# First norm's rows on ScalarE, and the experts' choice at the beginning of VectorE's slot

**Trace summary.** How to read it: one execution, slowest core, us unless ns; L and a number is a source line. 1 busy time by engine, 2 the same in 40 slices (tenths; PEclk the granted TensorE clock), 3 DMA queues, 4 the chain that set the end, 5 groups by cost and what they waited for, 6 DMA issues and landing times.

```text
span 1264.4 us, 37849 instructions
## 1 busy us (share of the span) xinstructions
PE 1163.7 (92%) x12272; PEld 966.0 (76%) x12273; DVE 884.5 (70%) x3019; ACT 582.1 (46%) x1191; POOL 442.9 (35%) x354
## 2 busy tenths in 40 slices
PE   6479999999999999993399999999999999999886
PEld 5357777777777777773288888888888888888764
DVE  6768888898989898977355666655566655566553
ACT  4246666666666666651133333333333333333332
POOL 0000005060606060626344444544444544444432
PEclk9779999999999999995599999999999999999999
DMA  8312233343434243211123223233223223223221
GB/s 272 113 56 82 88 88 89 88 90 89 91 90 92 89 91 99 52 42 27 51 44 45 44 49 50 46 50 47 45 46 50 47 49 50 45 43 50 43 32 25
DMA packets 78793, 84.65 MB, mean 67 GB/s; under 512 B 25856, under 2 KB 68928, under 8 KB 78560
## 3 DMA queue, kind: packets, MB, share of 16 engines
q1 hardware_dynamic: 51856, 52.83, 15.3%
q0 software_dynamic: 25024, 28.79, 14.6%
q10 hardware_dynamic: 1808, 1.64, 0.4%
HBM read 52.76 MB, written 30.37 MB: 66 GB/s over the span
## 4 chain that ended last, share of the span: by engine, by line
PE 42%; issue 3%; DMA 3%; DVE 2%; ACT 1%; POOL 1%; POOLq 0%; ACTq 0%; DVEq 0%
PE bY L1246 21%; PE bH L1263 19%; PE bX L1230 2%; DMA x<-xln_rows,from_id 1%; DMA out_rows<-y,to_id 1%; DVE act_hi L1333 1%; ACT act_f L1286 1%; DVE y L1345 0%; DVE act_lo L1334 0%; POOL out_rows L1195 0%; POOL x L1204 0%; POOLq L1119 0%; DVEq L1160 0%; DVE xT L1327 0%; ACTq L1286 0%
## 5 line engine op out<-in xcount | busy, mean ns | idle before, releaser
L1286 ACT ACTIVATE act_f<-bH,b 128x256 f32<-128x256 f32 (+1 forms) x472 | 190.1, 454 | 391.4 <-PE bH L1263 381.3
L1263 PE MATMUL bH<-xT,w_ffn_hi 128*128 128x256 bf16 (+1 forms) x1888 | 301.7, 266 | 5.8 <-issue 4.0
L872 POOL DMA_INDIRECT table_rows<-entry,slot_i x128 | 152.2, 1189 | 414.2 <-issue 209.1
L1195 POOL DMA_INDIRECT out_rows<-y,to_id x109 | 180.5, 1656 | 290.9 <-DVE y L1345 125.3
L1263 PE MATMUL bH<-xT,w_ffn_lo 128*128 128x256 bf16 (+1 forms) x944 | 249.7, 266 | 0.0
L1246 PE MATMUL bY<-w_ffn_hi,act_hi 128*128 x872 | 238.2, 273 | 4.1 <-DVE act_lo L1334 2.8
L1246 PE MATMUL bY<-w_ffn_hi,act_lo 128*128 x872 | 237.7, 273 | 0.0
L1246 PE MATMUL bY<-w_ffn_lo,act_hi 128*128 x872 | 237.7, 273 | 0.0
L1333 DVE CAST act_hi<-act_f 128x512 bf16<-128x512 f32 (+1 forms) x236 | 95.3, 404 | 187.4 <-ACT act_f L1286 187.1
L1263 PEld LDWEIGHTS bH<-xT,w_ffn_hi 128*128 x1888 | 174.6, 98 | 33.5 <-issue 8.3
L1334 DVE TENSOR_TENSOR act_lo<-act_f,act_hi 128x512 bf16<-128x512 f32 (+1 forms) x236 | 153.8, 652 | 8.1
(11 more groups left out here) (211 smaller groups left out, 2019.1 us busy)
## 6 DMA issues: line engine op xcount, KB each, us to landing
w_stage<-in_w_ffn SPq DMA_DIRECT2D x32, 512.0 KB, 4.5
out_rows<-h SPq DMA_DIRECT2D x32, 204.0 KB
xln_rows<-x SPq DMA_DIRECT2D x32, 204.0 KB
h<-in_txt SPq DMA_DIRECT2D x32, 154.0 KB
h_again<-in_txt SPq DMA_DIRECT2D x32, 154.0 KB
pat<-in_patches SPq DMA_DIRECT2D x12, 384.0 KB, 5.2
table_rows<-entry,slot_i POOLq DMA_INDIRECT x128, 2.9
x<-xln_rows,from_id POOLq DMA_INDIRECT x109, 2.8
```

Source lines behind the costliest of these rows:

```text
L872: nc.gpsimd.indirect_dma_start(dram["table"], bass.IndirectOffsetOnAxis(ap=slot_i[0:N, b, i:i + 1], axis=0), entry[0:N, b, i, :], None).th ...
L1195: nc.gpsimd.indirect_dma_start(dram["out"], bass.IndirectOffsetOnAxis(ap=to_id[:, k % 2, h:h + 1], axis=0), y[:, k % 2, h], None, compute_ ...
L1263: mm = nc.tensor.matmul(bH[b][:, f * TILE:f * TILE + P * row_parts(u)], lhs, xT[:, at, p, kc, 0:P * row_parts(u)], start=i == 0, stop=i == ...
L1286: ins = nc.scalar.activation(act_f[:, 2 * b + f, cols], bH[b][:, f * TILE:f * TILE + P * row_parts(u)], ACT.Gelu, bias=m.b1[:, bass.ds(e * ...
```

**Timings so far.**

| what | value |
|---|---|
| median of 3 runs | 1269.55 us (1265.14 to 1274.51) |
| the profiled execution's own time | 1266.23 us |
| its span in the profile | 1264.4 us |
| busy PE / DVE / ACT / POOL | 1163.7 / 884.5 / 582.1 / 442.9 us |
| mean granted TensorE clock | 0.963 of full speed |

**Reference program.**

```python
h = concatenate([tok(x, W), txt], axis=1)                      # 64 x 102 x 256
h = h + attn(layernorm(h), Wq, Wk, Wv, gq, gk, Wo, bo, ln_w, ln_b)
h = h + ffn(layernorm(h), Wg, W1, b1, W2, b2)

# attn: x is the row-normalised h; it is normalised once more inside
q, k = l2norm(heads(x_norm @ Wq)), l2norm(heads(x_norm @ Wk)); v = heads(x @ Wv)
modulation = sigmoid((q k^T - 0.29514) * 15) * (q . gq) * (k . gk)
out = (modulation @ v) @ Wo + bo
# ffn: logits = x @ Wg; the two best of 8 experts per row, their weights,
# each row's place in its expert's list by running counts (cumsum of the masks)
```

**Patch.** The rows x1 of the first norm are written by ScalarE (keep_x1, at the next slot's beginning, behind keep_turned(0)) as h * ln_scale + shift; VectorE writes the shift, -mean * ln_scale, over the mean. TensorE makes the first scores ahead of the transposes of x1. The choice of experts (route) runs interleaved with the gates, the row statistics and the gated values at the beginning of VectorE's slot, in every slot that chooses and has scores; before, it was interleaved with the inverse root. The chain of place stays with the inverse root. SyncE's program is as before: its wait for x1_ready stands where it stood.

```diff
@@ -514,7 +514,7 @@
         W = 2 * E
         rank_ps, count_ps = lambda n: bQK1[:, 0:PAIR * n * W], lambda n: bQK1[:, GB * W:(GB + 1) * W]
 
-        names = """x1_ready x1T_done x1T_hi x1T_lo qk_done v_done v_copied sq_ready inv_ready
+        names = """x1_shift_ready x1_ready x1T_done x1T_hi x1T_lo qk_done v_done v_copied sq_ready inv_ready
             qn_ready qkT_done qkT_ready score_done sig_ready gate_ready gate_q_ready x2_shift_ready vgate_ready
             col_done cg_ready c_ready wo_done h2_ready x2_ready xln_stored x2T_done x2T_ready lg_done
             lg_read masks_ready pos_done pos_read entry_ready w_hi_ready w_lo_ready dve_steps2
@@ -694,13 +694,13 @@
                     turn(0)
                 if has_p:
                     project_qk(0)
+                if has_a:
+                    scores(a, 0, 0)
                 if ok(1, SLOTS):
                     pe.wait_ge(q["x1_ready"], s)
                     if ok(ROUTE + 1, SLOTS):
                         pe.wait_ge(q["lg_read"], r)
                     transposes(x1, q["x1T_done"])
-                if has_a:
-                    scores(a, 0, 0)
                 if s in place_in:
                     first, n = place_in[s]
                     pe.wait_ge(q["masks_ready"], first + n)
@@ -794,6 +794,16 @@
                             act.wait_ge(q["inv_ready"], s)
                     nc.scalar.activation(qk_sq[0:N, b], bQK[b][0:N, :], ACT.Square).then_inc(q["sq_ready"], 1)
 
+                def keep_x1(b):
+                    n = s - 1
+                    if b == 0:
+                        act.wait_ge(q["x1_shift_ready"], n + 1)
+                        if late(n, 1):
+                            act.wait_ge(q["x1T_done"], n)
+                    ins = nc.scalar.activation(x1[0:N, b], h[0:N, n % 2, b], ACT.Identity, bias=mv[0:N, 0, b, 0:1], scale=ln_scale[0:N, b:b + 1])
+                    if b == PAIR - 1:
+                        ins.then_inc(q["x1_ready"], 1)
+
                 def keep_x2(b):
                     n = o - 1
                     if b == 0:
@@ -812,6 +822,9 @@
                     keep_gates(o, 1)
                 if has_a:
                     keep_turned(0)
+                if ok(1, SLOTS):
+                    keep_x1(0)
+                    keep_x1(1)
                 if has_p:
                     squares_of(0)
                 if ok(1, SLOTS):
@@ -980,33 +993,50 @@
                         yield True
                     gate_collapse(a, 0)
 
+                def gates():
+
+                    if has_a:
+                        dve.wait_ge(q["v_copied"], 2 * a + 2)
+                        st.mark(v.tensor_tensor(gate[0:N], vg[0:N, :, D:], m.gate_bias[0:N].unsqueeze(1).to_broadcast([N, PAIR, 2 * HEADS]), ALU.add))
+                        gate_added = st.n
+                    if ok(0, SLOTS):
+                        dve.wait_ge(h_loaded[s % 2], 32 * (s // 2 + 1))
+                        st.mark(v.bn_stats(stats[0:N, 0, 0], h[0:N, s % 2, 0]))
+                        yield True
+                    if has_a:
+                        dve.wait_ge(st.sem, gate_added)
+                        st.mark(v.tensor_tensor(gate[0:N], gate[0:N], was[:, NQK:NV2].rearrange("n (b h) -> n b h", b=PAIR), ALU.mult))
+                        gate_added = st.n
+                        yield True
+                    if ok(0, SLOTS):
+                        st.mark(v.bn_stats(stats[0:N, 0, 1], h[0:N, s % 2, 1]))
+                        yield True
+                    if has_a:
+                        dve.wait_ge(st.sem, gate_added)
+                        v.tensor_copy(gate_q[0:N], gate[0:N, :, 0:HEADS].unsqueeze(3).to_broadcast([N, PAIR, HEADS, HD])).then_inc(q["gate_q_ready"], 1)
+                        yield True
+                        v.tensor_tensor(gate[0:N, :, HEADS:], gate[0:N, :, HEADS:], ln_undo[0:N, a % RING].unsqueeze(2).to_broadcast([N, PAIR, HEADS]),
+                                        ALU.mult).then_inc(q["gate_ready"], 1)
+                        yield True
+                        dve.wait_ge(q["gate_ready"], a + 1)
+                        if late(a, 1):
+                            dve.wait_ge(q["col_done"], 2 * a)
+                        for b in range(PAIR):
+                            ins = v.tensor_tensor(
+                                v_pad[0:N, b, :, 0:3:2, :], vg[0:N, b, 0:D].rearrange("n (j u d) -> n j u d", u=2, d=HD),
+                                gate[0:N, b, HEADS:].rearrange("n (j u) -> n j u", u=2).unsqueeze(3).to_broadcast([N, HALF, 2, HD]), ALU.mult)
+                            if b == PAIR - 1:
+                                ins.then_inc(q["vgate_ready"], 1)
+                            yield True
+
                 if has_o:
                     gate_collapse(o, 1)
-                if has_a:
-
-                    dve.wait_ge(q["v_copied"], 2 * a + 2)
-                    st.mark(v.tensor_tensor(gate[0:N], vg[0:N, :, D:], m.gate_bias[0:N].unsqueeze(1).to_broadcast([N, PAIR, 2 * HEADS]), ALU.add))
-                if ok(0, SLOTS):
-                    dve.wait_ge(h_loaded[s % 2], 32 * (s // 2 + 1))
-                    st.mark(v.bn_stats(stats[0:N, 0, 0], h[0:N, s % 2, 0]))
-                if has_a:
-                    st.settle()
-                    st.mark(v.tensor_tensor(gate[0:N], gate[0:N], was[:, NQK:NV2].rearrange("n (b h) -> n b h", b=PAIR), ALU.mult))
-                if ok(0, SLOTS):
-                    st.mark(v.bn_stats(stats[0:N, 0, 1], h[0:N, s % 2, 1]))
-                if has_a:
-                    st.settle()
-                    v.tensor_copy(gate_q[0:N], gate[0:N, :, 0:HEADS].unsqueeze(3).to_broadcast([N, PAIR, HEADS, HD])).then_inc(q["gate_q_ready"], 1)
-                    v.tensor_tensor(gate[0:N, :, HEADS:], gate[0:N, :, HEADS:], ln_undo[0:N, a % RING].unsqueeze(2).to_broadcast([N, PAIR, HEADS]),
-                                    ALU.mult).then_inc(q["gate_ready"], 1)
-                    dve.wait_ge(q["gate_ready"], a + 1)
-                    if late(a, 1):
-                        dve.wait_ge(q["col_done"], 2 * a)
-                    for b in range(PAIR):
-                        ins = v.tensor_tensor(
-                            v_pad[0:N, b, :, 0:3:2, :], vg[0:N, b, 0:D].rearrange("n (j u d) -> n j u d", u=2, d=HD),
-                            gate[0:N, b, HEADS:].rearrange("n (j u) -> n j u", u=2).unsqueeze(3).to_broadcast([N, HALF, 2, HD]), ALU.mult)
-                    ins.then_inc(q["vgate_ready"], 1)
+                if s in choose_in and has_a:
+                    dve.wait_ge(q["lg_read"], sum(choose_in[s]))
+                    in_turn(st, route(*choose_in[s]), gates())
+                else:
+                    for _ in gates():
+                        pass
                 if ok(1, SLOTS):
                     dve.wait_ge(q["w_hi_ready"], s)
                     v.tensor_tensor(m.w_ffn_lo[:, bass.ds(s - 1, 1)].rearrange("p o c -> p (o c)"), w_stage[:, (s - 1) % 2],
@@ -1032,6 +1062,8 @@
                     sum_squares(0)
                 st.settle()
                 if ok(0, SLOTS):
+                    if late(s, 1):
+                        dve.wait_ge(q["x1_ready"], s)
                     for b in range(PAIR):
                         st.mark(v.bn_aggr(mv[0:N, 0, b], stats[0:N, 0, b]))
                 if has_o:
@@ -1055,7 +1087,7 @@
                 chains = []
                 if ok(0, SLOTS) or has_p or has_o:
                     chains.append(inverse_sqrt(nc, st, q["inv_ready"], now, squares[0:N], inv_t[0:N]))
-                if s in choose_in:
+                if s in choose_in and not has_a:
                     dve.wait_ge(q["lg_read"], sum(choose_in[s]))
                     chains.append(route(*choose_in[s]))
                 if s in place_in:
@@ -1078,6 +1110,10 @@
                 if ok(0, SLOTS):
                     st.mark(v.tensor_tensor(ln_undo[0:N, s % RING], now[:, NR2:NCOLS], squares[0:N, NR2:NCOLS], ALU.mult))
                     st.mark(v.tensor_tensor(ln_scale[0:N], now[:, NV1:NR2], now[:, NR2:NCOLS], ALU.mult))
+                if ok(0, SLOTS):
+                    st.settle()
+                    v.scalar_tensor_tensor(out=mv[0:N, 0, :, 0], in0=mv[0:N, 0, :, 0], scalar=-1.0, in1=ln_scale[0:N],
+                                           op0=ALU.mult, op1=ALU.mult).then_inc(q["x1_shift_ready"], 1)
                 if has_p:
                     normalise(0)
                 if has_r:
@@ -1086,13 +1122,6 @@
                     dve.wait_ge(q["lg_done"], r + 1)
                     at = slice(PAIR * ((k - ROUTE) % RING), PAIR * ((k - ROUTE) % RING + 1))
                     v.tensor_copy(logits[0:N, at], lg_ps[0:N, :].rearrange("n (b e) -> n b e", e=E)).then_inc(q["lg_read"], 1)
-                if ok(0, SLOTS):
-                    st.settle()
-                    if late(s, 1):
-                        dve.wait_ge(q["x1T_done"], s)
-                    for b in range(PAIR):
```

(2 more changed lines are left out.)

**Outcome.** The kernel now needs 5.0% more time.

The changed kernel takes 1342.28 us (median, 1327.02 to 1350.63), and the kernel before, measured beside it, 1274.88 us: a ratio of 1.0505, with a 95% interval of 1.0456 to 1.0555. By the medians it is slower by about 67 us. A ratio counts only the runs within 1.5% of the fastest of the same kernel, so it differs a little from the quotient of the medians.

The account below looks back on a forecast made before the run. TensorE, busy 50.00 of 50 us in attention, was taken as the bound. About 36 us of new waits, less a little back from VectorE, gave 1304 us, range 1254 to 1328; slower by over 1% had chance 0.6.

Parts of the forecast that it names:

- That relief of VectorE pays little: Attention stage: TensorE, in order and without visible gap, limits, so taking two operations (0.73 us a slot) off VectorE gains little.
- the strongest opposite case: Attention slots: VectorE's chain sets the slot and weights land in time, saving 0.58 us times 32 slots, 18.6 us: 1251 us.
- The chain from x1 to TensorE: Attention slot: later x1 delays the weights' load, ScalarE's conversion and turned operand (319.4 instead of 317.57), so TensorE's second scores wait.
- +1.2 us on some 30 slots, about 36 us: Attention slots: loss from the late weights, taken between +1.8 us a slot and +0.9 with the shortest landing.
- 5.0 us from the load's issue to its landing: Expert weights' load in a slot: issued near 311.0, it takes 5.0 us and arrives at 316.0; shortest landing 4.1.
- The moved choice of experts, counted as nothing: VectorE's slot: the choice only moves within the slot and fills gaps there, so its effect is nothing.

**Why the prediction had the way right and the size wrong.**

**The main cause.** The change moved x1, the rows of the first norm, from the end of VectorE's slot into the next slot on ScalarE. SyncE issues the load of the slot's chunk of expert weights behind its wait for x1, so the load went out some 2.5 us later, ScalarE's cast waited for it, ScalarE's in-order work behind the cast came late, and TensorE, which had been busy nearly without a gap, was held. Behind some of these holds its granted clock fell as well. That is the loss from 1274.88 to 1342.28 us. With only the chunk's load moved ahead of that wait, the changed kernel took 1263.38 us, 0.9994 of the kernel before; with only the late load put into the kernel before, the ratio was 1.0726 (1351.07 and 1362.29 us in the runs that it compares).

**That relief of VectorE pays little: right.** The prediction read TensorE's 50.00 of 50 us as the limit. With the chunk's load moved ahead, VectorE was busy for 13.8 us less in 400 us, and the time did not move; the strongest opposite case, a saving of 18.6 us down to 1251 us, did not come about.

**The chain from x1 to TensorE: right, but for one link.** The prediction put the end of x1 at 2.6 us after its old place, behind the turned keys, and the load 0.7 us behind it. In the changed kernel x1 ended at 332.94 and the load went out at 333.68, 1.7 us behind the end of the turned keys (331.98); before, it went out 0.8 us ahead of that end (308.44 and 309.22). One link was not named: TensorE was held first by its product with the values, which waits for the sigmoid (0.25 us in that slot, 2.42 us in the worst one shown), and only then by the second scores.

**+1.2 us on some 30 slots, about 36 us: this term was mis-sized.** With it the forecast was 1304 us, and at most 1328 us; the median came to 1342.28 us. In the profiled runs the 28 intervals from the fourth to the last cast of a chunk, one interval to a slot, grew by 78.7 us. For an ordinary slot the price was about right: twenty of them grew by 1.4 us each on average, 27.8 us in all. The other eight grew by 6.4 us each, 50.9 us in all, and the sum had no term for what lay in them: it took TensorE's rate as given behind a wait. In the trace, a hold of 2.42 us with TensorE busy for 0.58 us of 3 was followed by 15 us at a granted clock of 0.50. The interval with this hold took 22.22 us instead of 15.46, although the cast at its end waited for nothing. TensorE is idle for 2.03 us of it; in the 15 us at 0.50 it shows no gap, so the other 4.7 us that the interval gained are put down to the clock: more than the hold itself. In the eight intervals together TensorE's idle time grew by 13.0 us, and about 38 us are left. That the clock fell in each of the eight (0.62 to 0.76 on average) is read from the trace; that it alone makes up the 38 us was not isolated by a run.

The Trainium skill, page "TensorE: Matmul & The Clock Gate", section "HAM oscillation — how this bites in real kernels", describes a kernel in which the wait for a transfer between groups of products makes the gate lower the clock again, so that the next group starts cold. The trace agrees for the longest holds behind a late chunk: the clock fell to 0.50 at each of the five of 2.42 to 3.90 us, and it stayed at 1.00 from 100 to 500 us in the kernel that issues the chunk early. At shorter holds it fell in some cases (0.74 to 0.85 us) and not in others (0.89 and 0.99 us).

**5.0 us from the load's issue to its landing: near, but not where it matters.** The median was 4.4 us. In five slots just behind the making of places (the rows' places in the experts' lists), however, the cast came 6.0 to 7.5 us after the load's issue, while GpSimd wrote the table (in the one shown, 3.32 us of idle time before the cast). Those were the longest waits for a chunk once the stage was running, up to 4.80 us, and an interval with a stretch at the lower clock followed each of them.

**The moved choice of experts, counted as nothing: not contradicted.** With the choice put back beside the inverse root, the changed kernel took 1338.40 us, still 1.0600 of the time before.

**What to carry to other kernels.**

When work moves to another engine, look up everything that waits for its semaphore, and above all what stands behind that wait in a queue's program order: here two transfers that have nothing to do with each other shared an order, and the one behind inherited the delay. Issue a load that depends on nothing new ahead of a wait that may come late. And where TensorE runs without a gap, price a new hold in two parts, the wait itself and the stretch at the lower clock that may follow; in the slot with the hold of 2.42 us the second was the larger, with about 4.7 us.

**What the runs showed of the hardware.**

At a hold of 2.42 us the granted clock fell to 0.50, and it stayed there for the next 15 us while the profile showed TensorE busy throughout; an ordinary slot, with holds of 0.25 and 0.21 us, kept 1.00 (320 to 350 us in the changed kernel). Between these the length of the hold did not decide: holds of 0.74 to 0.85 us were followed by the lower clock, while holds of 0.89 and 0.99 us, and one of 1.97 us in the kernel with the choice put back, were not. At the lower clock 32 products with the values took 1.59 us instead of 0.91. In the kernel that issues the chunk early, right behind the second norm's rows in SyncE's order, the chunk's landing took 7.1 us at the median against 4.5 before, at no cost, since it went out 13.3 us ahead of its cast in the slot shown.
